# Eight transformer layers on one core: the second normalisation of half 1 moves from the vector to the scalar engine

**Profiler page.** One profiled execution on the slowest core, in us unless ns is written; L12 is line 12 of the kernel. 1 busy time (PEld: TensorE's weight loads), 2 busy tenths in 40 slices (PEclk: granted clock), 3 DMA queues, 4 the chain that ended last, 5 costly groups with the idle time before them and its releaser, 6 DMA issues.

```text
span 647.5 us, 9307 instructions
## 1 busy us (share of the span) xinstructions
PE 583.9 (90%) x3248; PEld 404.0 (62%) x3248; DVE 414.7 (64%) x1024; ACT 319.0 (49%) x506; POOL 116.4 (18%) x94
## 2 busy tenths in 40 slices
PE   9677899999978989889898989888899997999997
PEld 4466677888853746555554646455567886465597
DVE  4799536567588485667757585766755567644354
ACT  4074234344435565656657565755654343444352
POOL 1320240333000111013110311101112272100000
PEclk9888999999999999999999999999999999999999
DMA  4124704810004010010101010010000000000001
GB/s 109 51 58 99 210 3 113 171 28 1 1 22 142 0 51 1 5 47 1 49 0 49 0 49 0 17 32 0 1 2 0 1 1 0 0 1 1 1 2 32
DMA packets 43897, 21.85 MB, mean 34 GB/s; under 512 B 14656, under 2 KB 40971, under 8 KB 43862
## 3 DMA queue, kind: packets, MB, share of 16 engines
q1 hardware_dynamic: 43862, 21.40, 12.5%
HBM read 20.79 MB, written 0.52 MB: 33 GB/s over the span
## 4 chain that ended last, share of the span: by engine, by line
PE 67%; DVE 21%; ACT 5%; issue 4%; POOL 2%; DVEq 0%; ACTq 0%; POOLq 0%
PE ps L1606 9%; PE ps L1624 9%; PE ps L1700 8%; PE ps L1706 6%; PE ps L1830 5%; PE ps L1848 4%; PE ps L1661 3%; PE ps L1678 3%; PE ps L1356 2%; PE ps L1854 2%; DVE stat L882 2%; PE ps L1686 2%; DVE yt L876 2%; POOL rstd L522 2%; ACT cf L608 2%
## 5 line engine op out<-in xcount | busy, mean ns | idle before, releaser
L703 ACT ACTIVATE zr<-ps 128x512 fp32r<-128x512 f32 x96 | 57.4, 598 | 81.2 <-PE ps L1606 77.6
L522 POOL TENSOR_TENSOR rstd<-rv,minus_half 128x4 f32<-128x4 f32 x34 | 47.3, 1391 | 272.9 <-DVE rv L891 272.9
L1133 DVE SCALAR_TENSOR_TENSOR zr<-ps,zr 128x512 fp32r<-128x512 f32 x96 | 64.6, 690 | 49.3 <-ACT zr L703 48.9
L1706 PEld LDWEIGHTS ps<-wl,z 128*128 128x128 f32 x512 | 64.0, 192 | 17.5 <-ACT z L773 8.7
L1700 PE MATMUL ps<-cf,wl 128*128 128x512 f32 x128 | 65.3, 612 | 7.0 <-ACT cf L608 7.0
L1706 PE MATMUL ps<-wl,z 128*128 128x128 f32 x512 | 68.4, 276 | 0.0
L876 DVE TENSOR_TENSOR yt<-ps,z 128x512 f32<-128x512 f32 x32 | 22.1, 692 | 67.8 <-ACT z L778 40.2
L1327 DVE SCALAR_TENSOR_TENSOR z<-z,kc 128x512 f32<-128x512 f32 x48 | 34.5, 751 | 39.0 <-ACT z L832 37.3
L832 ACT ACTIVATE z<-ps,cols 128x512 f32<-128x512 f32 x48 | 32.9, 688 | 48.1 <-PE ps L1830 48.0
L1356 PE MATMUL ps<-filler 128*128 128x512 bf16 x217 | 54.5, 391 | 0.9 <-POOL filler L511 0.9
L773 ACT ACTIVATE z<-ps,vl 128x512 f32<-128x512 f32 x64 | 43.1, 687 | 24.1 <-PE ps L1700 23.9
(11 more groups left out here) (258 smaller groups left out, 1099.3 us busy)
## 6 DMA issues: line engine op xcount, KB each, us to landing
wl<-in_L_attn_W SPq DMA_DIRECT2D x16, 256.0 KB
big<-in_L_cond_weight SPq DMA_DIRECT2D x32, 64.0 KB, 1.7
arena<-in_L_cond_expert_wi SPq DMA_DIRECT2D x1, 1024.0 KB, 6.6
arena<-in_L_cond_expert_wo SPq DMA_DIRECT2D x4, 256.0 KB, 7.5
big<-in_L_ffn_q_w SPq DMA_DIRECT2D x2, 512.0 KB, 5.2
big<-in_L_ffn_k_w SPq DMA_DIRECT2D x2, 512.0 KB, 7.3
tree_v<-in_L_ffn_v_w SPq DMA_DIRECT2D x2, 512.0 KB, 6.9
arena<-in_L_cond_share_wi SPq DMA_DIRECT2D x1, 768.0 KB, 6.9
```

Source lines behind the costliest of these rows:

```text
L522: nc.gpsimd.tensor_tensor(rstd[:, half, :], rv[:, half, :], minus_half[:, :], ALU.pow).then_inc(S_["rstd"], 1)
L703: nc.scalar.activation(hidden_part(h, n, 0), ps[h][:, n % 2, :], ACT.Relu).then_inc(S_[k + "_hi"], 1)
L1133: V.scalar_tensor_tensor(hidden_part(h, n, 1), ps[h][:, n % 2, :], 0.0, hidden_part(h, n, 0), ALU.max, ALU.subtract).then_inc(S_[k + "_lo" ...
L1706: ins = T.matmul(ps[h][:, 2, tok(h, i)], z(h, c)[:, tok(h, i)], wl[s][:, 4 * D + FF + c * D:4 * D + FF + (c + 1) * D], start=False, stop=( ...
```

**Starting point.**

| | before |
|---|---|
| median of three runs | 652.55 us |
| span of the profiled execution | 647.5 us |
| TensorE matmul busy | 583.9 us (90%) |
| VectorE busy | 414.7 us (64%) |
| ScalarE busy | 319.0 us (49%) |
| GpSimd busy | 116.4 us (18%) |
| chain that ended last | PE 67%, DVE 21%, ACT 5%, issue 4%, POOL 2% |

**Reference program.**

```python
fmap = lambda t: jax.nn.elu(t) + 1.0
for i in range(NUM_BLOCKS):                      # 8 layers
    residual = x
    Q = fmap(x @ Wq[i] + bq[i])
    K = fmap(x @ Wk[i] + bk[i])
    value = x @ Wv[i] + bv[i]
    KV = jnp.einsum('nsh,nsh->nh', K, value)
    Ksum = jnp.sum(K, axis=1)
    Z = 1.0 / (Q * Ksum[:, None, :] + EPS_ATTN)
    V = Q * KV[:, None, :] * Z
    x = _ln(gelu(V @ Wo[i] + bo[i]) + residual, ln1_s[i], ln1_b[i])
    residual = x
    h = gelu(x @ W1[i] + b1[i])
    x = _ln(gelu(h @ W2[i] + b2[i]) + residual, ln2_s[i], ln2_b[i])
```

**Change tried.** For half 1's second normalisation VectorE no longer centres `yt` and no longer multiplies by `rstd`; it writes the negated means. GpSimd multiplies them by `rstd` (`shift`), and ScalarE writes each of the four tiles of `xn` as `yt * rstd + shift`, between half 0's feature maps and its `ratio`. TensorE turns those tiles after half 0's bias rows, ahead of its attention output, with five warming matmuls there instead of eight. ScalarE does the affine before loading the GELU table. In half 0, queries are projected and worked before keys. A load changes its semaphore, and the counts of `xn` go from eight a layer to six. After the last layer, half 1's normalisation stays on VectorE.

```diff
+            def shifts(l):                                   # GpSimd
+                pool.wait_ge(S_["rstd"], norm_count(l, 1, 1) + 2)
+                nc.gpsimd.tensor_tensor(shift[:, :], minus_mean[:, :], rstd[:, 1, :], ALU.mult).then_inc(S_["shift"], 1)
...
                 if l > 0:
                     root(norm_count(l - 1, 1, 1) + 2, 1)
+                    shifts(l - 1)
...
-                if h == 0:                                   # ScalarE, feature_maps
-                    keys()
                 act.wait_ge(S_["f_q"], l * 2 + (h + 1))
                 nc.scalar.activation(z(h, 4), ps[h][:, 0, :], ACT.Exp, bias=col(V_BQ, s)).then_inc(S_["f_qe"], 1)
-                if h == 1:
-                    keys()
+                keys()
...
+            def normal_rows(l):
+                act.wait_ge(S_["shift"], l + 1)
+                for i in range(TILES):
+                    linear(xn[:, 1, i, :], yt[:, 1, i, :], shift[:, i:i + 1], rstd[:, 1, i:i + 1]).then_inc(S_["xs"], 1)
...
             def layer(l, s, first=False):
                 feature_maps(l, 0, s)
+                if not first:
+                    normal_rows(l - 1)
                 ratio(l, 0)
-                gelu_o(l, 0)
                 if not first:
                     affine(l - 1, 1, 1 - s, 1)
+                gelu_table()
+                gelu_o(l, 0)
...
                 own.sync()                                   # VectorE, moments
+                if turned is not None:
+                    V.tensor_scalar(turned[:, :], mv[:, h, :, 0], -1.0, None, ALU.mult)
                 V.tensor_scalar(rv[:, h, :], mv[:, h, :, 1], eps, None, ALU.add).then_inc(S_["var"], 1)
...
                 if not first:
-                    moments(1, EPS_LN, own.n)
-                    centred = centre(1)
-                k_done = keys(l, 0)
-                less = queries_less(l, 0)
-                summed = key_sums(0, k_done)
-                denominator(0, summed, queries(0, s, less))
+                    moments(1, EPS_LN, own.n, minus_mean)
+                q_done = queries(0, s, queries_less(l, 0))
+                denominator(0, key_sums(0, keys(l, 0)), q_done)
                 weighted_values(l, 0, s)
-                if not first:
-                    scale(l - 1, 1, 1, centred)
                 sums(l, 0, 0)
...
+            def turn_rows(l):                                # TensorE
+                for i in range(TILES):
+                    pe.wait_ge(S_["xs"], l * TILES + i + 1)
+                    ins = T.transpose(ps[1][:, 1, tok(1, i)], xn[:, 1, i, :], ident)
+                ins.then_inc(S_["f_tr"], 1)
...
-                projections(l, 0, s, first, (1, 0, 2))
+                projections(l, 0, s, first, (0, 1, 2))
                 turns_back(0)
                 keep_warm(8, ps[1][:, 0, :])
                 biases(l, 0, s)
-                keep_warm(8, ps[1][:, 0, :])
+                if not first:
+                    turn_rows(l - 1)
+                keep_warm(5, ps[1][:, 0, :])
                 attn_out(l, 0, s)
-                if not first:
-                    turns(l - 1, 1, 1)
                 projections(l, 1, s, first, (0, 1, 2))
```

More of the change, by code:

```diff
@@ L242, in network @@
         rstd = sb("rstd", [P, 2, TILES])
+        minus_mean = sb("minus_mean", [P, TILES])
+        shift = sb("shift", [P, TILES])
         small = sb("small", [P, 2, 64])
@@ L298, in network @@
         S_ = Sems()
-        names = """ld_rb p_rb p_pool p_own ld_const ld_ids ld_x ld_rows0 ld_rows ld_a1 ld_a ld_b ld_cat ld_c ld_d ld_gv ld_e ld_f0 ld_f1 ld_g ld_h st_out
+        names = """ld_rb p_rb p_pool p_own ld_const ld_ids ld_x ld_rows0 ld_rows ld_a1 ld_a ld_b ld_cat ld_d ld_gv ld_e ld_f0 ld_f1 ld_g ld_h st_out
             dve k_mem p_mm p_mmc p_keyb p_hot
             p_gw
-            x_tr x_f a_hid a_relu a_mask a_out a_tr a_cond var rstd xn
+            x_tr x_f a_hid a_relu a_mask a_out a_tr a_cond var rstd xn shift xs
             b_qk b_k b_rep b_qe b_vr b_vx b_sc b_sub b_exp b_pt b_ctx b_ctxc b_out b_res b_tr c_act
@@ L430, in _ @@
             load(token_bias[:, :], row("L0_attn_bo").to_broadcast([P, D]), "ld_b")
-            load(cat_bias[:, :], I["L0_cond2_bias"], "ld_c")
+            load(cat_bias[:, :], I["L0_cond2_bias"], "ld_a")
             for n, name in enumerate(("bo", "b2")):
@@ L584, in layer @@
                         pool.wait_ge(S_["ld_g"], 16 * (4 + L2S + TYPES))
-                    pool.wait_ge(S_["xn"], l * 8 + 4 + 6)
+                    pool.wait_ge(S_["xn"], l * 6 + 4 + 6)
                     split(arena[:, f].rearrange("p a n -> p (a n)"), lambda part: w_part(f, part), "g_w")
@@ L757, in ratio, with gelu_table @@
                 nc.scalar.activation(z(h, 10), z(h, 10), ACT.Exp, scale=-1.0).then_inc(S_["f_ratio"], 1)
+            def gelu_table():
                 nc.scalar.preload_act_table_set("gelu_apprx_tanh_and_others")
+            def normal_rows(l):
+                act.wait_ge(S_["shift"], l + 1)
+                for i in range(TILES):
+                    linear(xn[:, 1, i, :], yt[:, 1, i, :], shift[:, i:i + 1], rstd[:, 1, i:i + 1]).then_inc(S_["xs"], 1)
             def gelu_o(l, h):
@@ L882, in stats, with moments @@
                     own.step(V.bn_stats(stat[:, h, i, :], yt[:, h, i, :]))
-            def moments(h, eps, seen):
+            def moments(h, eps, seen, turned=None):
                 own.after(seen)
@@ L1257, in _ @@
             lead = own.n
-            per += lead + TILES + 2
+            per += lead + TILES + 1
             with dve.Fori(0, LAYERS // 2 - 1) as it:
@@ L1388, in _ @@
             pe.wait_ge(S_["p_hot"], 4)
-            pe.wait_ge(S_["ld_a"], 16 * 5)
-            pe.wait_ge(S_["ld_c"], 16)
+            pe.wait_ge(S_["ld_a"], 16 * 6)
             pe.wait_ge(S_["a_relu"], 5)
@@ L1683, in turns @@
                 for part in range(2):
-                    pe.wait_ge(S_["xn"], l * 8 + (4 * n + 2 * h + part + 5))
+                    pe.wait_ge(S_["xn"], l * 6 + (4 * n + 2 * h + part + 5))
                     for i in range(part * (TILES // 2), (part + 1) * (TILES // 2)):
                         ins = T.transpose(ps[h][:, 1, tok(h, i)], xn[:, h, i, :], ident)
+                ins.then_inc(S_["f_tr"], 1)
[3 more added lines that the diff above has]
+                    ins = T.transpose(ps[1][:, 1, tok(1, i)], xn[:, 1, i, :], ident)
                 ins.then_inc(S_["f_tr"], 1)
```

**Outcome.** Slower: a run takes 0.97% more time than it did.

The kernel after the change takes 656.57 us (median of ten runs, 654.27 to 662.51); the kernel before, in ten runs beside it, 651.89 us. The ratio is 1.0097 with a 95% interval of 1.0071 to 1.0123: slower by about 1%.

What follows compares the result with a forecast made beforehand. A 36.0 us chain of waits bounds each layer. Gains of 0.24 and 0.15 to 0.2 us make 0.4 a layer, less something for ScalarE, over seven layers about 2.6 us: 650.0 us, between 646.8 and 653.4.

Steps and rivals of the forecast that it cites:

- The denominator 0.24 us earlier.: At the layer's head, on VectorE: centring leaves the chain and a negation joins, so the denominator comes at 339.62, not 339.86.
- The rest of the 1.6 us: Half 1's projections follow the attention output some 1.6 us sooner; the next turns wait for half 0's xn, leaving 0.15 to 0.2.
- the 2.6 us of the forecast: Whole kernel: 0.4 us gained a layer, less something for ScalarE's fuller schedule, over seven layers.
- ScalarE has room.: ScalarE idled 2.71 us before the logarithm; rows end near 340.3, table load at 343.8, before the GELU's input at about 344.05.
- The rival: GpSimd's multiplication takes 1.49 us; logarithm, weighted values and GELU table 0.4 to 0.7 us late, about 656 us; slower side 0.13.
- The step that failed: TensorE, ahead of half 0's turns: projections come some 1.6 us sooner, then wait for xn; no cost was put on waiting.

**Why the prediction was wrong.**

The forecast was 650.0 us (646.8 to 653.4) from 652.55; measured were 656.57 us, 1% slower than the kernel beside it, and outside the range.

**The main cause, by its number.** With nine instead of four warming matmuls (on zeros, their result never read) ahead of half 0's first turns (TensorE's transposes of its normalised rows), and nothing else different, the changed kernel takes 647.24 us, 0.43% less than the kernel before beside it (649.67 us); with none there it takes 665.70 us, 2.7% more; with its own four it is 1.0% slower than before. The change itself saves time. What it loses is TensorE's clock: half 1's projections now end earlier, the normalised rows of half 0 that TensorE needs next do not come earlier by as much, TensorE idles 1.17 us in a place where it had been busy, and in four of eight layers of the profile the granted clock then dropped from 1.00 to 0.50 for more than 3 us (nearly 7 in layer 0). A full layer with such a drop lasts 37.33 to 37.35 us, one without from layer 2 on 35.63 to 35.75, one before the change 36.02 to 36.07. From profile to profile the four layers with a drop lost 7.09 us and the other four won 1.17.

**Step by step:**

- *The denominator 0.24 us earlier.* Right: the denominator starts 0.29 us earlier after the layer's first GELU (5.45 against 5.74 us), and so does the attention output (8.72 against 9.01 us).
- *The rest of the 1.6 us is lost in a wait for half 0's normalised rows; 0.15 to 0.2 us more is kept.* Right in kind, 0.11 us in size: together 0.40 us in the layer traced, 0.27 to 0.41 us in full layers from layer 2 on that kept their clock. With the idle filled, the gain over the kernel before is 0.43% of 649.67 us, 2.8 us (interval 1.0 to 4.5 us), and 2.28 us in the layers of the two profiles, beside the 2.6 us of the forecast.
- *ScalarE has room.* Right, though with less to spare than put down: the four rows took 1.65 us, about 0.41 us each, where a quarter of 0.63 us plus a start had been assumed. The GELU table was in place at 345.35 us, and the GELU began 0.33 us later, as soon as the attention output had landed.
- *The rival: a slow multiplication on GpSimd would delay the logarithm and the table.* It did not happen: the multiplication took 0.50 us, not 1.49, and the logarithm started 6.34 us after the layer's first GELU, where it had been 6.46. The slower side came by another road; that this rival's 656 us lies near the time measured is chance.
- *The step that failed* is the price of that very wait. The forecast saw that TensorE would come up to 1.6 us early and stand waiting for half 0's rows, and put the price of waiting at nothing, without a reason given. All matmul durations behind it were then taken at the full clock. With the clock at 0.50, four feed-forward products took 3.58 us instead of 1.98. Before the change, the four warming matmuls in that place covered the wait in layers 1 to 7: they ended 0.16 us after half 0's rows were there. With the work ahead of them shortened, about 1.1 us more of them were called for.

The Trainium skill's page "TensorE: Matmul & The Clock Gate", section "What's actually happening", states that the array's clock has two levels, half when idle and full when busy, and that activity is what releases the lower one. The trace agrees in both: windows read 1.00 or 0.50 (or between, where a change falls inside one), and filling the idle stretch with matmuls on zeros kept it at 1.00 in all eight layers. Its section "HAM oscillation — how this bites in real kernels" describes a loop in which every round's wait, of some 3 to 5 us, throws the clock back. Here shorter waits did, and not in every round: with 1.17 us of idle in four layers of eight, with 2.04 us in seven of seven, and with the gap filled in none, in the one profile of each.

Open stays why some layers are hit and others not: the same waits of 1.17 and 0.87 us stand in layers 4 and 5, and only layer 5 lost its clock.

**What to carry to other kernels.**

When a change brings TensorE sooner to a wait that ends no sooner, price that wait twice: once as time (here nothing) and once by the clock of what follows it (here 1.6 us in four products). Look in the profile for the warming matmuls ahead of that wait and add as many as fill the time that was freed: five more matmuls, 1.10 us together, turned a loss of 1.0% into a gain of 0.4%. When TensorE's busy time rises although it does less, read the granted clock in windows of 1 us before looking for any other cause.

**What the runs showed of the hardware.**

Waits as short as 1.17 us and 0.87 us, with 0.77 us of transposes between them, were enough to be followed by the lower clock. They were not always enough: the clock fell in four of eight layers of the changed kernel. Nor does the length of one wait decide: ahead of the layers the kernel before has a wait of 2.37 us, and the clock read 1.00 from 180 to 200 us. Its line:

```profile
187.34 0.73 PE L1624 MATMUL ps<-zr 128*128 128x512 f32 x2 [2.37 <-DVE zr L1133]
```

Layer 0 of the kernel before has the same two waits, and there the clock stayed at 1.00; in the changed kernel's layer 0 it fell. Timelines of the two, before first:

```profile
205.37 0.77 PE L1686 MATMUL ps<-kc,xn 128*128 128x128 f32 x4 [1.18 <-DVE xn L902]
...
207.01 1.98 PE L1700 MATMUL ps<-cf,wl 128*128 128x512 f32 x4 [0.87 <-ACT cf L608]
```

```profile
204.53 0.77 PE L1699 MATMUL ps<-kc,xn 128*128 128x128 f32 x4 [1.17 <-DVE xn L921]
...
206.17 3.08 PE L1720 MATMUL ps<-cf,wl 128*128 128x512 f32 x4 [0.87 <-ACT cf L616]
```

The times of the changed kernel scatter along with the clock: its ten runs go from 654.27 us at a mean clock of 0.979 to 662.51 us at 0.966. ScalarE's rows of 128 x 128 took 0.41 us each where 128 x 512 took 0.76 us (`cf`, the same operation from another source): four small ones cost about twice one large one.
